# A first aggregation pass in plain fp32, with the adjacency as the stationary operand

## The diff under test

In the first pass only, the operands change places. Each 128x128 block of the adjacency piece, as loaded and unsplit, is the stationary operand, and the moving operand is `h0`, the fp32 features of 128 nodes with a 129th column of ones. Eight fp32 matmuls of 129 columns for a piece give messages and column sums at once, as nodes x features, so that nothing is turned, copied to SBUF or summed apart. VectorE no longer splits the pieces of this pass; ScalarE still reads each of them once for the row sums. The features of this pass are not split either. `h0` lies in the last five places of `kept`. All 32 pieces of a superchunk go through the ring; the other eleven places of `kept` are loaded with adj_t, one after every tenth piece, and the last five after the pass. The loops of this pass are unrolled on every engine.

```diff
+H0_AT = SC * len(KEPT) - 5
+NODE = 2 * P
+FIRST = SC * KT
...
+        def nodes(parity, j, a=0, b=P + 1):
+            at = parity * 4 * BANK + j * NODE
+            return ps[:, at + a:at + b]
...
+        h0 = kept[:, H0_AT:, :].rearrange("p a n -> p (a n)")[:, 0:KT * (P + 1)]\
+            .rearrange("p (k f) -> p k f", f=P + 1)
...
     SyncE
+            def first_pass(s):
+                for k in range(KT):
+                    n = s * KT + k
+                    if n >= RING:
+                        eng.wait_ge(pieces_used, n - RING + 1)
+                        eng.wait_ge(row_summed, n - RING + 1)
+                    eng.dma_start(ring[:, n % RING, :], adj[k * P:(k + 1) * P, s * WIDE:(s + 1) * WIDE])\
+                       .then_inc(ring_landed[n % RING], 16)
+                    if n % 10 == 9 and n // 10 - 1 in range(H0_AT):
+                        load_kept(n // 10 - 1)
...
     ScalarE
-                split_hi(j, rows[:, j % 2, :, :], ACT.Relu)
+                eng.activation(h0[:, j * TH:(j + 1) * TH, 0:P], rows[:, j % 2, :, :], ACT.Relu).then_inc(h0_ready, 1)
...
+                def sum_rows(k):
+                    n = G * PER + k
+                    eng.wait_ge(ring_landed[n % RING], 16 * (n // RING + 1))
+                    if n >= HI:
+                        eng.wait_ge(row_summed, n - HI + 1)
+                    eng.activation(hi[:, k % HI, :], ring[:, n % RING, :], ACT.Copy,
+                                   accum_out=row_part[:, k, s:s + 1]).then_inc(row_summed, 1)
...
     VectorE
-                run(bulk, steps)
+                run(None if p == 0 else bulk, steps)
...
-                eng.wait_ge(csum_turned[h], G + 1)
-                eng.reciprocal(inv_raw[:, h, :], tail(h)[:, 0:TH]).then_inc(inv_step[h], 1)
+                eng.wait_ge(pieces_used, (G + 1) * PER)
+                eng.reciprocal(inv_raw[:, h, :], node_sums(s % 2, h)).then_inc(inv_step[h], 1)
...
-                    op = eng.scalar_tensor_tensor(out=rows[:, h, q, :], in0=tail(h, q),
+                    op = eng.scalar_tensor_tensor(out=rows[:, h, q, :], in0=nodes(s % 2, h * TH + q, 0, P),
...
     TensorE
+                def gather(k):
+                    n = G * PER + k
+                    if s == 0 and k % TH == 0:
+                        eng.wait_ge(h0_ready, k // TH + 1)
+                    if k == 0 and s >= 2:
+                        for h in range(2):
+                            eng.wait_ge(x_updated[h], s - 1)
+                    eng.wait_ge(ring_landed[n % RING], 16 * (n // RING + 1))
+                    for j in range(2 * TH):
+                        op = eng.matmul(nodes(s % 2, j), ring[:, n % RING, j * P:(j + 1) * P], h0[:, k, :],
+                                        start=k == 0 and j % 2 == 0, stop=k == KT - 1, skip_group_check=True)
+                    op.then_inc(pieces_used, 1)
...
-                run(bulk, steps)
+                run(gather if p == 0 else bulk, steps)
```

More of the change, by code:

```diff
@@ L27 @@
 LO = 4
-ADDED = ((18,), (0, 2, 4, 6, 8, 10, 13, 18, 21, 23, 25, 27), (0, 2, 4, 6, 8, 14, 19, 23, 25, 27))
-SUM_USED = 29
+H0_AT = SC * len(KEPT) - 5
+NODE = 2 * P
+FIRST = SC * KT
 LN_EPS = 1e-5
@@ L59, in build @@
         lo = sb("lo", [P, LO, WIDE], F32R)
-        piece_sum = sb("piece_sum", [P, WIDE])
         h_hi = sb("h_hi", [P, KT, P], F32R)
@@ L82, in build @@
         minus_half = sb("minus_half", [P, 2 * TH])
-        csum_rows = sb("csum_rows", [P, 2, P])
         inv_raw = sb("inv_raw", [P, 2, TH])
@@ L100, in acc, with node_sums @@
             return ps[:, bass.ds((parity * 2 + h) * BANK + a, b - a)]
-        def csum(h):
-            return ps[:, (4 + h) * BANK:(5 + h) * BANK]
+        def nodes(parity, j, a=0, b=P + 1):
+            at = parity * 4 * BANK + j * NODE
+            return ps[:, at + a:at + b]
+        def node_sums(parity, h):
+            at = parity * 4 * BANK + h * TH * NODE
+            return ps[:, at:at + TH * NODE].rearrange("p (q f) -> p q f", f=NODE)[:, :, P]
         def tail(h, q=None):
@@ L117, in build @@
         ring_landed = sems("ring_landed", RING)
-        kept_landed = sems("kept_landed", len(KEPT))
-        kept_t_landed = sems("kept_t_landed", len(KEPT))
+        kept_landed = sems("kept_landed", SC * len(KEPT))
+        h0_ready = sem("h0_ready")
+        row_summed = sem("row_summed")
         hi_ready = sem("hi_ready")
         lo_ready = sem("lo_ready")
-        piece_added = sem("piece_added")
         pieces_used = sem("pieces_used")
@@ L126, in build @@
         acc_copied = sem("acc_copied")
-        csum_copied = sem("csum_copied")
-        csum_turned = sems("csum_turned", 2)
         stats_done = sems("stats_done", 2)
@@ L185, in joined, with whole_program @@
             return {k: first.get(k, []) + second.get(k, []) for k in first.keys() | second.keys()}
-        def whole_program(eng, superchunk, tails, refill, between, last_tail, unrolled=False):
+        def whole_program(eng, superchunk, tails, refill, between, last_tail, unrolled=(0,)):
             def rest(base, p, kind):
-                if unrolled and p in (1, 2):
+                if p in unrolled:
                     for s in range(1, SC):
-                        superchunk(base + s, p, s, tails[kind](base + s - 1, s - 1))
+                        steps = tails[kind](base + s - 1, s - 1)
+                        if s == SC - 1 and refill is not None:
+                            steps = joined(steps, refill[kind](base))
+                        superchunk(base + s, p, s, steps)
                     return
@@ L232, in next_count, with copies @@
             return mlp_turn(base) * (SC - 1) + SC * (s + 1)
[L234 to L241, removed]
         def operand_count(G):
-            return 2 * G
+            return 2 * (G - SC)
+        def copies(G, h):
+            return 2 * (G - SC) + h + 1
         def mlp_turn(G):
@@ L254, in piece_source, with ring_slot, ring_count @@
                 return kept[:, bass.ds(s * len(KEPT) + KEPT.index(k), 1), :].rearrange("p a n -> p (a n)")
-            return ring[:, STREAMED.index(k) % RING, :]
+            return ring[:, ring_slot(k), :]
+        def ring_slot(k):
+            return (FIRST + STREAMED.index(k)) % RING
+        def ring_count(G, k):
+            return (G - SC) * (len(STREAMED) // RING) + (FIRST + STREAMED.index(k)) // RING + 1
         def load_x(eng, j):
@@ L269, in _, with load_kept @@
             load_x(eng, 0)
-            def kept_place(s, k):
-                return kept[:, bass.ds(s * len(KEPT) + KEPT.index(k), 1), :].rearrange("p a n -> p (a n)")
+            def load_kept(at):
+                b, i = divmod(at, len(KEPT))
+                k = KEPT[i]
+                eng.dma_start(kept[:, at, :], adj_t[k * P:(k + 1) * P, b * WIDE:(b + 1) * WIDE])\
+                   .then_inc(kept_landed[at], 16)
+            def first_pass(s):
[8 more added lines that the diff above has]
+                        load_kept(n // 10 - 1)
             def superchunk(G, p, s, steps):
-                src = adj if p == 0 else adj_t
+                if p == 0:
+                    first_pass(s)
+                    return
                 for k in range(KT):
-                    piece = src[k * P:(k + 1) * P, bass.ds(s * WIDE, WIDE)]
                     if k in KEPT:
[L279 to L288, removed]
+                        if p == 1 and isinstance(s, int):
+                            eng.wait_ge(pieces_used, FIRST)
+                            for at in range(H0_AT + KEPT.index(k), SC * len(KEPT), len(KEPT)):
+                                load_kept(at)
                         continue
@@ L292, in superchunk @@
                     if m >= RING:
[L293 to L296, removed]
+                        eng.wait_ge(lo_ready, (G - SC) * PER + STREAMED[m - RING] + 1)
+                    elif p == 1 and isinstance(s, int):
+                        eng.wait_ge(pieces_used, FIRST - RING + m + 1)
+                        eng.wait_ge(row_summed, FIRST - RING + m + 1)
+                    else:
+                        eng.wait_ge(lo_ready, (G - SC - 1) * PER + STREAMED[len(STREAMED) + m - RING] + 1)
+                    eng.dma_start(ring[:, ring_slot(k), :], adj_t[k * P:(k + 1) * P, bass.ds(s * WIDE, WIDE)])\
+                       .then_inc(ring_landed[ring_slot(k)], 16)
             no_tails = dict.fromkeys(("message", "message_end", "conv1", "conv1_end", "conv2", "conv2_end", "uv", "uv_end",
@@ L340, in step @@
                     def step(j):
-                        eng.wait_ge(pieces_used, (base + SC - 1) * PER + (j + 1) * TH)
+                        if kind != "message":
+                            eng.wait_ge(pieces_used, (base + SC - 1) * PER + (j + 1) * TH)
                         G, h = base + j // 2, j % 2
@@ L354, in superchunk @@
             def superchunk(G, p, s, steps):
+                def sum_rows(k):
[5 more added lines that the diff above has]
```

(93 more changed lines are left out.)

## What the kernel has to compute

```python
h = relu(layernorm(x))
x = x + (adj.T @ h) * inv(adj.sum(axis=0))[:, None]      # first pass; inv gives 0 where the sum is 0
h = relu(layernorm(x))
# adj_hat = adj + I, d1 = (adj_hat.sum(axis=1) + 1e-8) ** -0.5
x = x + relu((d1[:, None] * adj_hat * d1[None, :]) @ h @ W1)      # second pass
h = relu(layernorm(x))
x = x + relu((d2[:, None] * adj_hat * d2[None, :]) @ (h @ W2.T + b2))   # third pass
u = relu(layernorm(x))
for _ in range(3):                                       # the third u is not needed
    v = mlp_uv(adj @ u); u = mlp_vu(adj @ v)             # five more passes
x = x + v
```

## The kernel as it stood

| | |
|---|---|
| time, median of 3 runs | 1702.19 us (1702.01 to 1704.24) |
| span of the profiled execution | 1704.4 us |
| PE busy | 1680.3 us (99%) |
| DVE busy | 1471.6 us (86%) |
| ACT busy | 1267.8 us (74%) |
| POOL busy | 86.9 us (5%) |
| DMA moved | 492.54 MB, mean 289 GB/s |

### One profiled run, no edit

The page is one execution under the profiler, slowest core; times in us unless marked ns, Lnnn a source line. Parts: engine busy times, 40 slices in busy tenths (PEclk is TensorE's granted clock), DMA queues, the critical chain, the costliest instruction groups (busy, mean ns, idle before and its releaser), DMA issues.

```text
span 1704.4 us, 26271 instructions
## 1 busy us (share of the span) xinstructions
PE 1680.3 (99%) x7508; PEld 1355.3 (80%) x7508; DVE 1471.6 (86%) x1815; ACT 1267.8 (74%) x1570; POOL 86.9 (5%) x61
## 2 busy tenths in 40 slices
PE   7999999999999999999999999999999999999998
PEld 6777878788888888887777788877778887777786
DVE  8798988988788988998899888987889888988886
ACT  5566567777777788787787777877788777877775
POOL 2200023000000000000000000000000000000000
PEclk9999999999999999999999999999999999999999
DMA  9778878988777888888888888887888888898994
GB/s 319 249 258 281 299 255 277 319 281 276 255 260 262 289 303 295 299 306 302 297 302 302 305 305 299 294 301 268 295 309 304 299 297 295 291 316 295 328 319 154
DMA packets 142659, 492.54 MB, mean 289 GB/s; under 512 B 15456, under 2 KB 23648, under 8 KB 142560
## 3 DMA queue, kind: packets, MB, share of 16 engines
q1 hardware_dynamic: 134160, 486.86, 83.0%
q10 hardware_dynamic: 7920, 3.93, 0.8%
q0 software_dynamic: 480, 0.53, 0.1%
HBM read 489.16 MB, written 2.10 MB: 288 GB/s over the span
## 4 chain that ended last, share of the span: by engine, by line
PE 96%; DVE 2%; issue 1%; ACT 1%; DMA 0%; POOL 0%; ACTq 0%; DVEq 0%; POOLq 0%
PE ps L837 27%; PE ps L816 27%; PE ps L819 27%; PE ps L902 4%; PE ps L833 3%; PE ps L841 3%; PE ps L918 2%; DVE lo L609 1%; PE ps L887 1%; PE ps L825 1%; PE ps L888 0%; PE ps L896 0%; PE ps L873 0%; PE ps L846 0%; PE ps L855 0%
## 5 line engine op out<-in xcount | busy, mean ns | idle before, releaser
L609 DVE TENSOR_TENSOR lo<-ring,hi 128x1024 fp32r<-128x1024 f32 x896 | 1078.5, 1220 | 162.2 <-ACT hi L373 128.4
L373 ACT ACTIVATE hi<-ring 128x1024 fp32r<-128x1024 f32 x784 | 829.6, 1060 | 264.5 <-PE ps L837 252.3
L816 PE MATMUL ps<-hi,h_lo 128*128 128x512 f32 x2048 | 679.4, 413 | 12.0 <-DVE h_lo L542 8.9
L837 PE MATMUL ps<-lo,h_hi 128*128 128x512 f32 x2048 | 640.7, 394 | 1.8 <-DVE lo L609 1.6
L819 PE MATMUL ps<-hi,h_hi 128*128 128x512 f32 x2048 | 636.6, 392 | 0.0
L816 PEld LDWEIGHTS ps<-hi,h_lo 128*128 128x128 f32 x2048 | 379.0, 189 | 120.3 <-issue 50.9
L819 PEld LDWEIGHTS ps<-hi,h_hi 128*128 128x128 f32 x2048 | 386.8, 189 | 84.7
L837 PEld LDWEIGHTS ps<-lo,h_hi 128*128 128x128 f32 x2048 | 380.3, 189 | 82.7 <-DVE lo L609 5.5
L370 ACT ACTIVATE hi<-ring 128x1024 fp32r<-128x1024 f32 x112 | 118.7, 1060 | 89.7 <-PE ps L841 69.6
L609 DVE TENSOR_TENSOR lo<-kept,hi 128x1024 fp32r<-128x1024 f32 x128 | 156.3, 1221 | 27.2 <-ACT hi L373 14.7
L373 ACT ACTIVATE hi<-kept 128x1024 fp32r (+1 forms) x112 | 118.9, 1061 | 33.6 <-PE ps L837 32.4
(11 more groups left out here) (88 smaller groups left out, 614.9 us busy)
## 6 DMA issues: line engine op xcount, KB each, us to landing
ring<-in_adj_t SPq DMA_DIRECT2D x784, 512.0 KB, 5.3
ring<-in_adj SPq DMA_DIRECT2D x112, 512.0 KB, 5.0
kept<-in_adj SPq DMA_DIRECT2D x16, 512.0 KB, 6.3
kept<-in_adj_t SPq DMA_DIRECT2D x16, 512.0 KB, 6.8
out<-xs ACTq DMA_DIRECT2D x8, 256.0 KB, 4.2
xs<-in_x ACTq DMA_DIRECT2D x7, 256.0 KB, 9.1
xs<-in_x SPq DMA_DIRECT2D x1, 256.0 KB, 2.8
mw<-in_L_gnn_uv_W POOLq DMA_DIRECT2D x3, 64.0 KB, 3.5
```

The source lines that it names most:

```text
L373: eng.activation(hi[:, k % HI, :], piece_source(k, s, G), ACT.Copy)\
L609: eng.tensor_tensor(lo[:, k % LO, :], piece_source(k, s, G), hi[:, k % HI, :].bitcast(F32), ALU.subtract).then_inc(lo_ready, 1)
L816: eng.matmul(acc(s % 2, h), b[:, k, :], hi[:, k % HI, h * BANK:(h + 1) * BANK], start=first, stop=False)
L837: op = eng.matmul(acc(s % 2, h), a[:, k, :], lo[:, k % LO, h * BANK:(h + 1) * BANK], start=False, stop=last)
```

## Expected

The prediction took TensorE to bound the first pass, which would end 53 us earlier; 4 us of DMA waits and 1 us for late-loaded pieces were added: 1702 - 53 + 5 = 1654 us, range 1638 to 1680.

## Measured

New time over old: 0.9699, so faster.

The kernel after the change takes 1654.0 us (median of 4 runs, 1651.9 to 1658.2) beside 1703.22 us for the kernel before (4 runs): ratio 0.9699, 95% interval 0.9684 to 0.9714, a gain of 49 us. The forecast was 1654 us, within 1638 to 1680.

A forecast was written before the change was run, and what follows sets the result against it.

The forecast's parts named there:

- TensorE sets the first pass, before and after: First pass: TensorE bounds it, busy 277.9 of 281.5 us before; ScalarE and VectorE stay below it after.
- A piece costs 2.2 us before and 1.73 to 1.79 us after: First pass, TensorE: about 283 us for 128 pieces before; eight fp32 matmuls a piece, 222 to 229 us, after.
- The low end: TensorE's piece after the change: 1.73 us, from 0.107, a quarter of a 512-column fp32 matmul's 0.43 us.
- The high end: TensorE's piece after the change: 1.79 us, from the MLP's 128-column fp32 records following each other by 0.111 us.
- The DMA nearly suffices, 4 us of waits for landings, 1 us for the five `kept` pieces loaded after the pass: First pass: 75 MB in about 229 us needs 328 GB/s, against 342 if filled; 5 us added in all.
- A slow first stretch of 2 us: Start of the first pass, TensorE: 2 us added for slow first work, after a start at about 9 us.
- The later passes unchanged: The seven passes after the first: no change in their time.
- The sum, 1654 us: Whole kernel: 1702 - 53 + 5 = 1654 us.
- the 238 us forecast without them: End of the first pass: near 238 us, 53 us earlier, before adding DMA waits and late loads.
- The way to a slower kernel: First pass: TensorE's granted clock stays at 1.2 GHz, pass about 456 us, kernel about 1877 us; slower given 0.08.

## Looking back

### Why the prediction was right

The main cause, shown: the column sums no longer cost TensorE anything. In the first pass before, TensorE spent 182.6 us on products, 92.5 us on column sums (87.2 on matmuls with ones, 5.3 on the sum of added pieces) and 3.0 us on turning results, with 3.6 us idle. After, the fp32 product takes 231.6 us, 49 more, and nothing else is left: 50.0 us less. With a start 0.5 us earlier this is the 50.5 us by which the second pass's first identity matmul moved, from 291.5 to 241.0 us. Two measurements fix it. The kernel before with its column sums left out (but for one piece in 32) took 1650.3 us, about what the changed kernel takes with them (1654.0). The changed kernel with the column of ones left out took 1654.8 us: the sums ride free. And fp32 is not what gains: with fp32 on the old sides, features stationary and the sums by matmuls of their own, the kernel took 1861.9 us, 9% above the one before.

**TensorE sets the first pass, before and after.** Right. Once started, it was idle 3.6 us before, all of it for ScalarE's copy of the sums and none for the split, and not at all after. TensorE's wait of the first pass before (engine, line, releaser: us, times, longest):

```profile
PE ps L833 <- ACT csum_rows L389: 3.6, 3, 1.2
```

With VectorE's 128 subtractions of 1.22 us put back, results unused, the changed kernel took 1652.97 us: relieving VectorE was worth nothing there.

**A piece costs 2.2 us before and 1.73 to 1.79 us after.** Right in size: 2.20 us (281.7 / 128) and 1.79 us. The low end took a quarter of a 512-column fp32 matmul, the high end the spacing of the 128-column ones. The high end held, and what sets it was not what the prediction had. It took the price as moving columns at 0.83 ns. With 64 columns the records still came 0.112 us apart, with 128 and 129 both 898 of them in 100.44 us, and only at 192 and 256 did the distance grow, to 0.162 and 0.215 us. By that price the 129th column would cost 1.7 us over the pass; it costs nothing. What makes the floor of 0.112 us fits the weight load that goes with every record: the loads of 128 stationary columns are as many, and as busy, as the matmuls (231.7 beside 231.9 us), and with the features stationary, where each load serves 512 moving columns, a piece took 1.717 us. At the start of the second pass the changed kernel's trace has two 128-column matmuls between longer ones, where the two can be told apart, though in fp32r:

```profile
241.02 0.22 PE L839 MATMUL ps<-ident_r,h_lo 128*128 128x128 f32 x1
241.08 0.27 PE L839 MATMUL ps<-ident_r,h_hi 128*128 128x128 f32 x1
...
241.02 0.19 PEld L839 LDWEIGHTS ps<-ident_r,h_hi 128*128 128x128 f32 x1
241.13 0.30 PEld L843 LDWEIGHTS ps<-lo,h_hi 128*128 128x128 f32 x2
```

The matmuls start 0.06 us apart and the loads 0.11, so a record of TensorE as such can follow sooner than 0.11 us. No run changed the load alone in fp32, so its being the load is the best reading and not shown.

The Trainium skill, in "TensorE: Matmul & The Clock Gate", section "LDWEIGHTS (loading the stationary operand)", gives a weight load as its columns divided by 1.2, which for 128 is an estimated 107 ns. With 64 moving columns a pair of load and matmul took 112 ns here, so it agrees to 5 ns, provided that matmul and load overlap in full. The same page's section "Back-to-back issue gap" has about 81 ns for a sustained 128-column matmul with its load, and names no type; for fp32 operands the changed kernel's trace has 112 ns for each of two records, and the measurement decides.

**The DMA nearly suffices, 4 us of waits for landings, 1 us for the five `kept` pieces loaded after the pass.** Wrong, by 5 us in all: both are zero on TensorE. The core drew 326 to 327 GB/s over the pass at 0.91 of the DMA's time. The one who waited for landings was ScalarE, 63.9 us in 61 waits. This fits what the two need for a piece, ScalarE 1.24 us (1.054 for the rounding, which had been forecast at 1.06, and 0.186 for reading its row sum) and TensorE 1.79: the faster of two readers waits at the ring, the slower finds its piece there.

**A slow first stretch of 2 us.** It was 3 us: 80 records in the first 11.9 us instead of the 107 of later. TensorE had done nothing before, and its first records came at about half the pace (17 in 3.99 us, 28 in the first 6 us), as the first matmuls of the kernel before did. The profile's clock figure is 1.00 for this stretch too, so it is the distance of the records that shows the slow pace, and not that figure.

**The later passes unchanged.** Right. From the second pass's first identity matmul to the end it was 1412.9 us before and 1411.0 after, and 1408.5 to 1413.5 over six other kernels with the same later passes.

**The sum, 1654 us.** The forecast put the second pass 48 us earlier (53 less the 5 us of waits); it came 50.5 us earlier, because the waits did not come while the pass itself ended at 240.0 us, 2 us later than the 238 us forecast without them. That the medians lie 49 us apart, and the time on the forecast to the microsecond, is partly luck: runs of the changed kernel alone spread over 6 us (1651.9 to 1658.2).

**The way to a slower kernel**, TensorE at half clock through the fp32 pass, 1877 us, did not happen: after the first 6 us the records came 0.112 us apart at a granted clock of 1.00, and not at twice that.

### What to carry to other kernels

When a side result (a row sum, a column sum, a count) costs the engine that bounds the stage, look for an operand order in which it is one more moving column instead of one more stationary block. Here 92.5 us of ones matmuls became a column that costs nothing, and this paid for a product that is 49 us dearer. With the fp32 product on the other side the kernel took 208 us more than the changed one, although the product itself is 4% cheaper there: its sums need full-size matmuls of their own. Price such a change by the spacing of records in a shape close to the new one, and by what the whole block costs, not by the type's name.

Before counting on moving columns saved or added, see whether the spacing goes with them at that size: with 128 stationary columns and fp32, from 64 to 129 they were free.

### What the runs showed that was not expected

- An fp32 matmul is two records. Each follows the one before by 0.429 us at 512 moving columns (54.94 us for 128), 0.215 at 256, 0.162 at 192, and by 0.112 at 129, 128 and 64: a floor where a price by the column had been assumed.
- With the column sums gone from the old form, TensorE's products and idle time together were 217 us, where they had been 186 us with the sums in place: VectorE's split, 1.22 us for a piece with the tail work between, was waited for 14.0 us by matmuls and 30.0 us by weight loads, which run ahead of them; another 9.6 us went to the copy of the sums' banks. The old form could not have used a cheaper column sum to the full.
- The DMA carried 326 GB/s over 240 us, 13 of the 40 slices of that time at 350 to 395, while TensorE never waited for it, with seven slots of 512 KB and a landing time of 5.6 us.
